# Routed experts: a four-tile expert takes its 512 columns in one unit instead of two units of 256

**Profile.** How to read it: one execution, slowest core, us unless ns; L and a number is a source line. 1 busy time by engine, 2 the same in 40 slices (tenths; PEclk the granted TensorE clock), 3 DMA queues, 4 the chain that set the end, 5 groups by cost and what they waited for, 6 DMA issues and landing times. The chain is left out here.

```text
span 2285.6 us, 29789 instructions
## 1 busy us (share of the span) xinstructions
PE 1945.9 (85%) x10353; PEld 1463.0 (64%) x10354; DVE 1289.3 (56%) x1864; ACT 771.2 (34%) x1382; POOL 463.1 (20%) x388
## 2 busy tenths in 40 slices
PE   3788888888699999999887787854998989998993
PEld 2333333332578888888755555643898988998993
DVE  4777778774423233233389999995443334443441
ACT  2366666667312112121141111112332323332430
POOL 3212122200000000000076767611020120221011
PEclk7799999999799999999988999976999999999997
DMA  6332333230110101000023333233342342443323
GB/s 181 69 65 61 64 62 65 52 59 2 55 56 0 55 0 55 0 0 0 3 90 80 85 79 85 64 131 121 118 130 77 110 117 85 129 130 77 124 66 97
DMA packets 66470, 165.70 MB, mean 72 GB/s; under 512 B 13016, under 2 KB 19384, under 8 KB 66264
## 3 DMA queue, kind: packets, MB, share of 16 engines
q1 hardware_dynamic: 55784, 140.55, 21.8%
q0 software_dynamic: 8960, 20.98, 4.7%
q10 hardware_dynamic: 1584, 2.36, 0.5%
HBM read 117.70 MB, written 24.64 MB: 62 GB/s over the span
## 5 line engine op out<-in xcount | busy, mean ns | idle before, releaser
L445 DVE TENSOR_REDUCE a_maxima<-a_ring 128x2 f32<-128x1024 f32 x256 | 300.3, 1217 | 22.1 <-PE a_ring L587 22.0
L360 ACT ACTIVATE a_weights<-a_score_ps 128x512 f32<-128x512 f32 x468 | 254.0, 595 | 165.0 <-PE a_score_ps L615 156.5
L1339 PE MATMUL c_y<-c_kv_hi,c_toeplitz 128*128 128x512 f32 x576 | 212.8, 453 | 72.5 <-DVE c_kv_lo L1226 71.7
L957 DVE TENSOR_TENSOR f_inter<-f_silu,f_gu_ps 128x512 f32<-128x512 f32 x64 | 44.0, 687 | 320.5 <-ACT f_silu L876 320.5
L1874 PE MATMUL e_unit<-e_x_hi,e_gu_hi 128*128 (+1 forms) x1024 | 179.0, 298 | 29.6 <-issue 29.6
L1809 DVE TENSOR_TENSOR e_inter<-e_silu,e_unit 128x256 f32<-128x256 f32 (+1 forms) x128 | 57.0, 446 | 250.6 <-PE e_unit L1874 198.1
L1339 PEld LDWEIGHTS c_y<-c_kv_hi,c_toeplitz 128*128 128x128 f32 x576 | 117.7, 209 | 125.2 <-issue 88.2
L1874 PEld LDWEIGHTS e_unit<-e_x_hi,e_gu_hi 128*128 128x128 f32 x1024 | 158.0, 194 | 40.4 <-issue 31.9
L1874 PE MATMUL e_unit<-e_x_hi,e_gu_lo 128*128 (+1 forms) x1024 | 178.1, 297 | 0.0
L1874 PE MATMUL e_unit<-e_x_lo,e_gu_hi 128*128 (+1 forms) x1024 | 177.9, 297 | 0.0
L1730 POOL DMA_INDIRECT sums<-e_y,r_add_rows x40 | 63.8, 1596 | 550.7 <-DVE e_y L1823 542.1
(11 more groups left out here) (253 smaller groups left out, 3703.3 us busy)
## 6 DMA issues: line engine op xcount, KB each, us to landing
r_raw<-in_experts SPq DMA_DIRECT2D x64, 768.0 KB, 4.2
c_toeplitz<-k_split SPq DMA_DIRECT2D x32, 512.0 KB, 4.9
f_raw<-in_ffn SPq DMA_DIRECT2D x16, 768.0 KB, 6.8
c_x_rows<-in_ctx_rows SPq DMA_DIRECT2D x32, 256.0 KB, 2.6
a_ctx_raw<-in_ctx SPq DMA_DIRECT2D x8, 512.0 KB, 3.7
a_stack0q<-a_qk_hi SPq DMA_DIRECT2D x64, 64.0 KB, 2.3
a_stack1k<-a_qk_hi SPq DMA_DIRECT2D x64, 64.0 KB, 2.3
a_stack1q<-a_qk_hi SPq DMA_DIRECT2D x64, 64.0 KB, 2.3
```

Source lines behind the costliest of these rows:

```text
L360: act.activation(weights[:, step % 2, 2 * u + half, :], score_ps[:, (2 * pair + half) % BANKS, :], ACT.Exp, scale=SCALE).then_inc(exp_done, 1)
L445: dve.tensor_reduce(maxima[:, h // 8, :, h % 8 // 2, tc], unit_banks(("max", m, i)), AX.X, ALU.max).then_inc(taken, 1)
L1339: mm = pe.matmul(y_ps[:, par, lc, :], toeplitz[:, slot, part, cols], products[:, par, mc, :], start=(mc == k == 0), stop=(mc == lc and k = ...
```

**Starting point.**

| What | Value |
| --- | --- |
| Median of 3 runs | 2290.17 us (2284.42 to 2291.09) |
| The profiled execution | 2287.34 us, its span 2285.6 us |
| TensorE busy over the span | 1945.9 us (85%) |
| VectorE, ScalarE, GpSimd busy | 1289.3 us (56%), 771.2 us (34%), 463.1 us (20%) |
| Gate and up matmuls of the experts (L1874) | three groups of 1024, of 179.0, 178.1 and 177.9 us busy |
| Gate and up matmuls in the experts with four tiles | 128x256, five experts (80 silu of 128x256, 48 of 128x320) |
| Idle of TensorE ahead of L1874 | 29.6 us in all, in 6 gaps, at the changes of expert |
| Granted clock of TensorE, 1870 to 1940 us | 0.98 (four-tile expert) |
| The same stretch, busy | PE 69.91, PEld 65.55, VectorE 32.04, ScalarE 27.05 us of 70 |

**Reference program.**

```python
gate_logits = jnp.einsum('bsd,de->bse', x, gate_kernel)
top_k_weights, top_k_indices = jax.lax.top_k(gate_logits, TOP_K)      # 2 of 8 experts
...
h0 = jnp.einsum('bsd,edm->bsem', x, w0_kernel)                        # gate, 512 -> 1024
h1 = jnp.einsum('bsd,edm->bsem', x, w1_kernel)                        # up, 512 -> 1024
inter = jax.nn.silu(h0) * h1
out = jnp.einsum('bse,bsem,emd->bsd', combine, inter, wo_kernel)      # down, 1024 -> 512
```

**Change tried.** The halving becomes a plan for each body of code. The plan for five tiles keeps two parts of 320 columns. The plan for four tiles has one part of 512 columns: one gate run and one up run per chunk, one silu, one product, one rounding and one remainder of 512 columns, both turns one behind the other, and the down matmuls of all four tiles in one run. Counters step by two for such a unit, so they agree at the end of each expert. At the first units of an expert TensorE now waits for all of the silus and products of the expert before, whose plan may have been the other. The split of the chunk two ahead stands behind the only part.

```diff
--- before.py
+++ after.py
@@ -1626,7 +1626,7 @@
         wd_hi, wd_lo = sb("wd_hi", [P, RING, T], F32R), sb("wd_lo", [P, RING, T], F32R)
         x_in = sb("x_in", [P, ST, T])
         x_hi, x_lo = sb("x_hi", [P, 2, TC * SLOTS], F32R), sb("x_lo", [P, 2, TC * SLOTS], F32R)
-        silu, inter = sb("silu", [P, 2, SLOTS // 2]), sb("inter", [P, 2, SLOTS // 2])
+        silu, inter = sb("silu", [P, SLOTS]), sb("inter", [P, SLOTS])
         inter_hi, inter_lo = sb("inter_hi", [P, 2, SLOTS], F32R), sb("inter_lo", [P, 2, SLOTS], F32R)
         y = sb("y", [P, ST, T])
         unit_ps = ctx.enter_context(nc.psum_tensor("e_unit", [P, 3, T], F32))
@@ -1645,15 +1645,35 @@
-        units = []
-        for m in range(CHUNKS):
-            for s in range(2):
-                units += [("gate", m, s), ("up", m, s)]
-                if 0 <= m - FIRST_TURN < ST:
-                    units += [("turn", m - FIRST_TURN, s)]
-        bank_of = {u: n % 3 for n, u in enumerate(units)}
-        assert len(units) % 3 == 0
         PAIRS, TURNS = 2 * CHUNKS, 2 * ST
+        class Plan:
+            def __init__(self, tiles):
+                self.tiles, self.parts = tiles, 1 if tiles * P <= T else 2
+                self.width, self.weight = tiles * P // self.parts, 2 // self.parts
+                self.units = []
+                for m in range(CHUNKS):
+                    for s in range(self.parts):
+                        self.units += [("gate", m, s), ("up", m, s)]
+                        for h in self.turns(m, s):
+                            self.units.append(("turn", m - FIRST_TURN, h))
+                self.bank_of = {u: n % 3 for n, u in enumerate(self.units)}
+            def turns(self, m, s):
+                if not 0 <= m - FIRST_TURN < ST:
+                    return ()
+                return (s,) if self.parts == 2 else (0, 1)
+            def cols(self, s):
+                return slice(s * self.width, (s + 1) * self.width)
+            def pairs(self, e, m, s):
+                return PAIRS * e + 2 * m + (s + 1) * self.weight
+        FULL, SHORT = Plan(ST), Plan(ST - 1)
         def is_first(e):
             return isinstance(e, int) and e == 0
@@ -1666,9 +1686,9 @@
             def either(e):
                 full = eng.value_load(routing.last_tile[0:1, bass.ds(e, 1)], min_val=0, max_val=1)
                 with eng.If(full > 0):
-                    body(e, ST)
+                    body(e, FULL)
                 with eng.Else():
-                    body(e, ST - 1)
+                    body(e, SHORT)
             either(0)
             with eng.Fori(1, EXPERTS - 1) as e:
@@ -1757,22 +1777,22 @@
                 for k in range(TURNS):
                     turn_high(0, k // 2, k % 2, k % 3)
-                def expert(e, tiles):
-                    half = tiles * P // 2
+                def expert(e, plan):
                     for m in range(CHUNKS):
                         c = CHUNKS * e + m
-                        for s in range(2):
-                            p = PAIRS * e + 2 * m + s
-                            act.wait_ge(gate_full, p + 1)
+                        for s in range(plan.parts):
+                            done, cols = plan.pairs(e, m, s), plan.cols(s)
+                            act.wait_ge(gate_full, done)
                             if not (is_first(e) and m == 0):
-                                act.wait_ge(mult_done, p - 1)
-                            act.activation(silu[:, s, 0:half], unit_ps[:, bank_of["gate", m, s], 0:half], ACT.Silu).then_inc(silu_done, 1)
-                            act.wait_ge(mult_done, p + 1)
+                                act.wait_ge(mult_done, done - 2)
+                            act.activation(silu[:, cols], unit_ps[:, plan.bank_of["gate", m, s], 0:plan.width], ACT.Silu).then_inc(silu_done, plan.weight)
+                            act.wait_ge(mult_done, done)
                             if not (is_first(e) and m < 2):
                                 act.wait_ge(down_done, c - 1)
-                            act.activation(inter_hi[:, m % 2, s * half:(s + 1) * half], inter[:, s, 0:half], ACT.Copy).then_inc(ihi_done, 1)
-                            if has_next(e) and ("turn", m - FIRST_TURN, s) in bank_of:
-                                turn_high(e + 1, m - FIRST_TURN, s, bank_of["turn", m - FIRST_TURN, s])
+                            act.activation(inter_hi[:, m % 2, cols], inter[:, cols], ACT.Copy).then_inc(ihi_done, plan.weight)
+                            if has_next(e):
+                                for h in plan.turns(m, s):
+                                    turn_high(e + 1, m - FIRST_TURN, h, plan.bank_of["turn", m - FIRST_TURN, h])
                             if s == 0 and (has_next(e) or m + AHEAD < CHUNKS):
                                 split(c + AHEAD, (m + AHEAD) % RING, CHUNKS // RING * e + (m + AHEAD) // RING)
@@ -1796,22 +1816,22 @@
                 for k in range(TURNS):
                     turn_low(0, k // 2, k % 2, k % 3)
-                def expert(e, tiles):
-                    half = tiles * P // 2
+                def expert(e, plan):
+                    tiles = plan.tiles
                     for m in range(CHUNKS):
                         c = CHUNKS * e + m
-                        for s in range(2):
-                            p = PAIRS * e + 2 * m + s
-                            dve.wait_ge(silu_done, p + 1)
-                            dve.wait_ge(up_full, p + 1)
+                        for s in range(plan.parts):
+                            done, cols = plan.pairs(e, m, s), plan.cols(s)
+                            dve.wait_ge(silu_done, done)
+                            dve.wait_ge(up_full, done)
                             if not (is_first(e) and m == 0):
-                                dve.wait_ge(ilo_done, p - 1)
-                            dve.tensor_tensor(inter[:, s, 0:half], silu[:, s, 0:half], unit_ps[:, bank_of["up", m, s], 0:half], ALU.mult).then_inc(mult_done, 1)
-                            dve.wait_ge(ihi_done, p + 1)
-                            cols = slice(s * half, (s + 1) * half)
-                            dve.tensor_tensor(inter_lo[:, m % 2, cols], inter[:, s, 0:half], inter_hi[:, m % 2, cols].bitcast(F32), ALU.subtract).then_inc(ilo_done, 1)
-                            if has_next(e) and ("turn", m - FIRST_TURN, s) in bank_of:
-                                turn_low(e + 1, m - FIRST_TURN, s, bank_of["turn", m - FIRST_TURN, s])
+                                dve.wait_ge(ilo_done, done - 2)
+                            dve.tensor_tensor(inter[:, cols], silu[:, cols], unit_ps[:, plan.bank_of["up", m, s], 0:plan.width], ALU.mult).then_inc(mult_done, plan.weight)
+                            dve.wait_ge(ihi_done, done)
+                            dve.tensor_tensor(inter_lo[:, m % 2, cols], inter[:, cols], inter_hi[:, m % 2, cols].bitcast(F32), ALU.subtract).then_inc(ilo_done, plan.weight)
+                            if has_next(e):
+                                for h in plan.turns(m, s):
+                                    turn_low(e + 1, m - FIRST_TURN, h, plan.bank_of["turn", m - FIRST_TURN, h])
                             if s == 0 and (has_next(e) or m + AHEAD < CHUNKS):
                                 split(c + AHEAD, (m + AHEAD) % RING)
                     dve.wait_ge(y_ready, 1)
@@ -1843,43 +1863,46 @@
                         pe.wait_ge(xlo_done, k - 2)
                     turn(0, k // 2, k % 2, k % 3)
-                def bank_free(e, unit):
-                    n = units.index(unit) - 3
-                    if n < 0 and is_first(e):
+                def bank_free(e, plan, unit):
+                    n = plan.units.index(unit) - 3
+                    while n >= 0 and plan.units[n][0] == "turn" and not has_next(e):
+                        n -= 3
+                    if n < 0:
+                        if not is_first(e):
+                            pe.wait_ge(silu_done, PAIRS * e)
+                            pe.wait_ge(mult_done, PAIRS * e)
                         return
-                    while n >= 0 and units[n][0] == "turn" and not has_next(e):
-                        n -= 3
-                    ep = e - 1 if n < 0 else e
-                    kind, m, s = units[n]
+                    kind, m, s = plan.units[n]
                     if kind == "gate":
-                        pe.wait_ge(silu_done, PAIRS * ep + 2 * m + s + 1)
+                        pe.wait_ge(silu_done, plan.pairs(e, m, s))
                     if kind == "up":
-                        pe.wait_ge(mult_done, PAIRS * ep + 2 * m + s + 1)
+                        pe.wait_ge(mult_done, plan.pairs(e, m, s))
                     if kind == "turn":
-                        pe.wait_ge(xlo_done, TURNS * (ep + 1) + 2 * m + s + 1)
-                def up(e, m, s, half):
+                        pe.wait_ge(xlo_done, TURNS * (e + 1) + 2 * m + s + 1)
+                def up(e, plan, m, s):
```

(39 more changed lines are left out.)

**Effect.** Faster: a run takes 1.7% less time than it did.

The changed kernel took 2249.33 us (median of 4 runs, 2248.6 to 2251.0) against 2287.3 us for the kernel before (2284.42 to 2291.09): ratio 0.9834, 95% interval 0.9814 to 0.9854, 38 us less. The forecast was 2275 us, in a range of 2268 to 2283 us. The direction was right, and the gain was two and a half times as large as forecast.

The account below looks back on a forecast made before the run. TensorE was taken to set the routed stage's time; 0.32 us (gate and up) plus 0.05 us (down) per chunk made 3.0 us per expert, 15 us over five, with gaps unchanged: 2275 us, range 2268 to 2283 us.

Parts of the forecast that it names:

- The pace of TensorE: Gate and up matmuls in four-tile experts: 5.76 us per chunk become 5.44 us; down matmuls give 0.05 us more.
- the forecast's 15 us: Five four-tile experts in the routed stage: 0.37 us per chunk, 3.0 us per expert, 15 us in all.
- The latency behind the longer unit is covered: Product, rounding and remainder at 512 columns add 2.5 us, hidden by the previous chunk's down run of 2.7 us.
- The splits behind the whole unit come in time: Weight splits, moved behind the whole unit, stay two chunks ahead; VectorE works about 4.2 us in a chunk of 8.6 us.
- The idle gap between experts, 2.88 us here, should stay: TensorE's idle time at a change of expert, read as 2.88 us, was expected to be unchanged.
- if the new code made the gap worse: Slower case (chance 0.03): gap and low-clock restart cost another 4 us at each of five experts, 20 us, about 2295 us.

**Why the forecast had the direction right and the size wrong.**

The outcome, 38 us, has two causes. The main one, 23.7 us in the account of the two traces, is the position of TensorE's code in memory, which the change shifted by accident, since the first expert's code, ahead of the loop, became shorter by 192 matmuls: 18.2 us less idle time at the changes of expert, and 5.5 us less for the first matmuls behind it, which run below full pace (slow restarts). The other is the wider unit itself, which gave what had been forecast, about 15 us. The changed kernel with its code shifted by half a block took 2266.62 us, and shifted by a whole block 2244.75 us.

**The pace of TensorE: right.** The forecast took 120 ns for a matmul of 256 columns and, from the dense stage, 227 ns for one of 512. The trace after shows 24 of 512 columns in 5.44 us, exactly that. The twelve down matmuls took 2.72 to 2.77 us, against about 2.72 us in the forecast. An expert without idle time behind it got faster by 3.06 us, against 3.0 us. With the loop's code moved half a block on, by 64 matmuls ahead of it that never run, the long gaps were back, and the changed kernel took 2266.62 us against 2284.92 us, ratio 0.9928, a gain of 16.5 us (12 to 21) that holds the forecast's 15 us. In its trace the stage was 18.2 us shorter than in the kernel before, 14.7 us of it steady pace, and most of the rest the gap from expert 3 to 4, which this position lacks.

**The latency behind the longer unit is covered: right.** The forecast counted 2.5 us for the product and its parts and 2.7 us of down matmuls to cover them. After the change TensorE has no wait for any of them in the stage. At the last chunk the down matmuls of the chunk before run on into those of the last one, 24 in 5.56 us, 0.1 us over full pace.

**The splits behind the whole unit come in time: right.** The splitting of the weights, moved behind the only unit of a chunk, still ends early enough: TensorE never waited for the split weights.

**"The idle gap between experts, 2.88 us here, should stay": this step failed.** It was read from one change of expert, and the smallest but one. The five gaps between experts had 24.5 us together, and with the slow restarts, the first expert's 2.0 us among them, 35.6 us, more than twice the gain of 15 us that was forecast. After the change the gaps had 6.3 us and the restarts 5.6 us, so the term put at 0 was 23.7 us. The forecast did treat "issue" as something that code can change, but only as a risk, and priced it the wrong way: "if the new code made the gap worse" by 4 us each. It was the same quantity, with the other sign. That the two traces differ here by 23.7 us in the change's favour is luck, and nothing in the forecast's argument leads to it.

**What that idle time is.** The trace names no semaphore for it and calls it "issue". In the three long gaps it is the fetch of TensorE's code, at the jump from the end of a five-tile body over the four-tile body and back to the head of the loop. Three runs show it, in which nothing executed was changed against the kernel they start from. The kernel before, with 64 dead matmuls (half a block of code that is never run) ahead of the loop, took 2269.93 us in place of 2284.92 us, and its gap from expert 1 to 2 fell from 6.75 to 2.27 us. The changed kernel with the same 64 took 2266.62 us and went back to gaps of 6.40, 6.56 and 6.77 us. With 128 it was at 2244.75 us and gaps of 1.92, 0 and 0 us. In the traces of these kernels, three or four packets of 16 KB on the queue of TensorE's code go with each gap of over 6 us. From expert 2 to 3 the changed kernel, as it is and with 128, had none of them and no idle time; the kernel before with 64 had one packet and none. The Trainium skill, in "Runtime: NRT & Kernel Launch", section "Instruction fetch mechanics", says that code is refilled in blocks of 16 KiB and that a taken branch to a block that isn't held stalls until it is fetched. This case's trace agrees with both: 79 packets were 1.29 MB, and the idle gaps behind five-tile experts, where there were any, were 1.9 to 7.1 us. The same section gives TensorE 128 KiB for code and also speaks of a window of two pages. The changed kernel issued 532 matmuls over 88 us, nearly all of expert 2, with no packet of TensorE's code; with a weight load each and some 256 instructions to a block that is about four blocks, so the measurement fits the first figure and not the second.

**Rivals that fell.** That the wider unit or its waits removed the idle time: the changed kernel with 64 dead matmuls has both, and the idle time too. That the shorter four-tile body in the loop did it: in the changed kernel with 192 dead matmuls behind that body the gaps stayed small (2.05 us from expert 1 to 2, 2250.93 us), and in the kernel before with 192 matmuls left out of it they stayed at 6.5 to 7.1 us, in a single run. That the wide unit in the loop was needed: with it in the first and the last expert alone, the gaps went to 2.05, 0 and 0 us, and the kernel took 2268.96 us against 2289.3 us.

**The two gains are not quite independent.** Without the fetches the two-unit kernel meets new waits: in the kernel before with 64 dead matmuls, TensorE waited 4.5 us for the next expert's rows and 3.5 us for ScalarE's silu and VectorE's low part of the product. With the wide unit at that position there is none of these waits, so there it was worth 2269.93 - 2244.75 = 25 us, by medians measured side by side.

**Left open.** Which blocks TensorE keeps at a jump was not seen, only the outcome at two positions half a block apart (and a whole block apart, the same). Nor was it seen why the changes between four-tile experts behave otherwise: from expert 3 to 4 the idle time was 2.88 us in the kernel before and 2.65 us in the changed kernel, but none in the changed kernel with 64 dead matmuls and none in the kernel before with 192 matmuls left out of the loop, in both of which the gaps behind five-tile experts were long; and from 4 to 5, also a jump back to the head of the loop, no kernel had any. The code of ScalarE and VectorE moved too with the change (37 packets on q14, which carries code of other engines than TensorE, in place of 63); what that alone is worth was not tried. Some of the waits for silu just told may come from it; that is not shown.

**What to carry to other kernels.**

Before pricing a change to a kernel with a loop or branches, add up the idle time that the trace puts down to "issue", and look for instruction packets in the DMA queues beside it. It is a cost of its own, and an edit that lengthens or shortens the code, even of a body that never runs, can move it either way. When a measured gain is larger than the rows allow, or a time differs where nothing executed has changed, shift the code by half a block (64 matmuls with their weight loads here) with dead instructions and time both kernels again before crediting the edit. For the wide unit itself: read the pace at the new width from another stage with the same pattern of passes; here it held to the hundredth of a microsecond.

**What was unexpected of the hardware.**

- 64 matmuls that never run made the kernel before faster by 15 us (2284.92 to 2269.93 us) and the changed kernel slower by 22 us (128 dead ones: 2244.75 us; 64: 2266.62 us).
- The five-tile body, some 1,050 TensorE instructions, ran a second time with no code packet in the changed kernel, and took 5 such packets in the kernel before.
- Behind an idle gap the restart was not equally slow each time. After 6.56 us of idle the granted clock was 0.79 on average over the next 14.1 us, and 48 matmuls of 512 columns took 14.02 us in place of 10.88 us. After 2.65 us of idle, from expert 3 to 4 of the changed kernel, they took 14.05 us as well, while after 1.53 us, from 6 to 7, they took 11.16 us. After 6.77 us, from 5 to 6 of the changed kernel with 64 dead matmuls, they took 12.61 us. So the length of the gap alone doesn't set it.
- Half a block of dead code brought back three gaps of over 6 us in the changed kernel and took away a fourth, from expert 3 to 4 (2.65 us to 0).
